# Grouped-query attention with normalisation, transposes and P V two, three and four units behind the scores

### What is the reference?

```python
# x: layer-normalised input; H = 64, HK = 8, HD = 64, WINDOW = 128
q = (x @ Wq.T + bq).reshape(B, S, H, HD).transpose(0, 2, 1, 3)
k = (x @ Wk.T + bk).reshape(B, S, HK, HD).transpose(0, 2, 1, 3)
v = (x @ Wv.T + bv).reshape(B, S, HK, HD).transpose(0, 2, 1, 3)
k = jnp.repeat(k, G, axis=1)
v = jnp.repeat(v, G, axis=1)
scores = jnp.einsum('bhqd,bhkd->bhqk', q, k) * scale
allowed = (qi >= kj) & (qi - kj < WINDOW)
scores = jnp.where(allowed[None, None], scores, neg)
sink = jnp.broadcast_to(sinks[None, :, None, None], (B, H, S, 1))
logits = jnp.concatenate([scores, sink], axis=-1)
probs = jax.nn.softmax(logits, axis=-1)[..., :-1]
o = jnp.einsum('bhqk,bhkd->bhqd', probs, v)
o = o.transpose(0, 2, 1, 3).reshape(B, S, H * HD)
return o @ Wo.T + bo          # added to x; seven more blocks follow
```

### What was edited?

Normalisation follows the scores by two units instead of one, the transposes and the copy of their result by three instead of one, P V by four instead of two. The probabilities P have four buffers instead of three, the statistics eight instead of four, and the other tiles move up behind them. A block of queries then has 68 steps on TensorE and VectorE instead of 66. In the exponentials ScalarE first waits for the maxima alone; the wait for the sink's gap stands behind the four exponentials, ahead of that of the sink.

```diff
@@ -514,18 +514,18 @@
         self.wq = c.sb("s1_wq", 3 * 1024, BF16, o).rearrange("p (s i n) -> p s i n", s=3, i=8)
         self.wo = c.sb("s1_wo", 3 * 1024, BF16, o + 6144).rearrange("p (s j n) -> p s j n", s=3, j=2)
         self.qp = c.sb("s1_q", 2 * 512, BF16, o + 12288).rearrange("p (s t) -> p s t", s=2)
-        self.P = c.sb("s1_p", 3 * 1024, BF16, o + 14336).rearrange(
-            "p (s u n) -> p s u n", s=3, u=4)
-        self.PT = c.sb("s1_pt", 2 * 1024, BF16, o + 20480).rearrange("p (s n) -> p s n", s=2)
...
-        self.st = c.sb("s1_st", 4 * 32, F32, o + 32928).rearrange("p (s k) -> p s k", s=4)
-        assert o + 33440 <= 229368
+        self.P = c.sb("s1_p", 4 * 1024, BF16, o + 14336).rearrange(
+            "p (s u n) -> p s u n", s=4, u=4)
+        self.PT = c.sb("s1_pt", 2 * 1024, BF16, o + 22528).rearrange("p (s n) -> p s n", s=2)
...
+        self.st = c.sb("s1_st", 8 * 32, F32, o + 34976).rearrange("p (s k) -> p s k", s=8)
+        assert o + 36000 <= 229368
         self.s_small = c.sem("s1_small")
         self.s_small_cast = c.sem("small_cast")
         self.s_wkv = c.sem("s1_wkv")
@@ -617,15 +617,15 @@
         self.pe_kv(e)
         for q in range(4):
             self.pe_q(e, 32 * q)
-            for n in range(64 * q, 64 * q + 66):
+            for n in range(64 * q, 64 * q + 68):
                 if n < 64 * q + 64:
                     if n % 2 == 0 and n < 64 * q + 62:
                         self.pe_q(e, n // 2 + 1)
                     self.pe_s(e, n)
-                if 64 * q < n <= 64 * q + 64:
-                    self.pe_t(e, n - 1)
-                if n >= 64 * q + 2:
-                    self.pe_pv(e, n - 2)
+                if 64 * q + 3 <= n < 64 * q + 67:
+                    self.pe_t(e, n - 3)
+                if n >= 64 * q + 4:
+                    self.pe_pv(e, n - 4)
             self.pe_o(e, q)
 
     def pe_kv(self, e):
@@ -690,7 +690,7 @@
             self.wait_ev(e, n - 2)
         for b in range(8):
             i = e.transpose(c.pbf(4 + n % 2)[:, b * 128:(b + 1) * 128],
-                            self.P[:, n % 3, b // 2, (b % 2) * 128:(b % 2 + 1) * 128], c.ident)
+                            self.P[:, n % 4, b // 2, (b % 2) * 128:(b % 2 + 1) * 128], c.ident)
         i.then_inc(self.s_tr, 1)
 
     def wait_ev(self, e, n):
@@ -745,21 +745,21 @@
                 e.tensor_copy(self.V[:, g - 15, :], c.pb[g % 6]).then_inc(self.s_v_ev, 1)
         e.wait_ge(self.s_pool, 2)
         for q in range(4):
-            for n in range(64 * q, 64 * q + 66):
+            for n in range(64 * q, 64 * q + 68):
                 if n < 64 * q + 64:
                     self.dve_max(e, n)
-                if 64 * q < n <= 64 * q + 64:
-                    self.dve_norm(e, n - 1)
-                    if n % 2 == 0:
-                        self.ev_t(e, n - 1)
-                if n >= 64 * q + 2 and n % 2 == 1:
-                    self.dve_o(e, (n - 2) // 2)
+                if 64 * q + 2 <= n < 64 * q + 66:
+                    self.dve_norm(e, n - 2)
+                if 64 * q + 3 <= n < 64 * q + 67 and n % 2 == 0:
+                    self.ev_t(e, n - 3)
+                if n >= 64 * q + 4 and n % 2 == 1:
+                    self.dve_o(e, (n - 4) // 2)
             self.dve_x(e, q)
 
     def dve_max(self, e, n):
-        c, st, j = self.c, self.st[:, n % 4, :], (n % 64) // 2
-        if n >= 4:
-            e.wait_ge(self.s_sexp, n - 3)
+        c, st, j = self.c, self.st[:, n % 8, :], (n % 64) // 2
+        if n >= 8:
+            e.wait_ge(self.s_sexp, n - 7)
         e.wait_ge(self.s_s, n + 1)
         e.reduce_max(st[:, 0:4], c.pp[n % 2].rearrange("p (u n) -> p u n", u=4), axis=AX.X,
                      negate=True).then_inc(self.s_nmax, 1)
@@ -771,7 +771,7 @@
                         ).then_inc(self.s_gap, 1)
 
     def dve_norm(self, e, n):
-        st = self.st[:, n % 4, :]
+        st = self.st[:, n % 8, :]
         e.wait_ge(self.s_exp, 4 * n + 4)
         e.wait_ge(self.s_sexp, n + 1)
         e.tensor_tensor(st[:, 20:24], st[:, 12:16], st[:, 16:20], ALU.add).then_inc(self.s_den, 1)
@@ -779,7 +779,7 @@
         e.reciprocal(st[:, 24:28], st[:, 20:24]).then_inc(self.s_rec, 1)
         e.wait_ge(self.s_rec, n + 1)
         for u in range(4):
-            p = self.P[:, n % 3, u, :]
+            p = self.P[:, n % 4, u, :]
             i = e.tensor_scalar(p, p, st[:, 24 + u:25 + u], None, ALU.mult)
         i.then_inc(self.s_norm, 1)
 
@@ -811,13 +811,13 @@
         c = self.c
         e.wait_ge(self.s_small, 80)
         for q in range(4):
-            for n in range(64 * q, 64 * q + 65):
+            for n in range(64 * q, 64 * q + 67):
                 if n < 64 * q + 64:
                     if n % 2 == 0:
                         self.act_q(e, n // 2)
                     self.act_exp(e, n)
-                if n > 64 * q and n % 2 == 1:
-                    self.ev_t(e, n - 1)
+                if n >= 64 * q + 3 and n % 2 == 1:
+                    self.ev_t(e, n - 3)
 
     def act_q(self, e, i):
         c = self.c
@@ -828,13 +828,14 @@
                      bias=self.bq[:, i % 32:i % 32 + 1]).then_inc(self.s_q_ev, 1)
 
     def act_exp(self, e, n):
-        c, st, j = self.c, self.st[:, n % 4, :], (n % 64) // 2
+        c, st, j = self.c, self.st[:, n % 8, :], (n % 64) // 2
+        e.wait_ge(self.s_max, n + 1)
+        if n >= 4:
+            e.wait_ge(self.s_tr, n - 3)
+        for u in range(4):
+            e.activation(self.P[:, n % 4, u, :], c.pp[n % 2][:, u * 256:(u + 1) * 256], AF.Exp,
+                         bias=st[:, 4 + u:5 + u], accum_out=st[:, 12 + u:13 + u]).then_inc(self.s_exp, 1)
         e.wait_ge(self.s_gap, n + 1)
-        if n >= 3:
-            e.wait_ge(self.s_tr, n - 2)
-        for u in range(4):
-            e.activation(self.P[:, n % 3, u, :], c.pp[n % 2][:, u * 256:(u + 1) * 256], AF.Exp,
-                         bias=st[:, 4 + u:5 + u], accum_out=st[:, 12 + u:13 + u]).then_inc(self.s_exp, 1)
         e.activation(st[:, 16:20], st[:, 8:12], AF.Exp).then_inc(self.s_sexp, 1)
 
 
```

More of the change, by code:

```diff
@@ L516, in __init__ @@
         self.qp = c.sb("s1_q", 2 * 512, BF16, o + 12288).rearrange("p (s t) -> p s t", s=2)
-        self.P = c.sb("s1_p", 3 * 1024, BF16, o + 14336).rearrange(
-            "p (s u n) -> p s u n", s=3, u=4)
-        self.PT = c.sb("s1_pt", 2 * 1024, BF16, o + 20480).rearrange("p (s n) -> p s n", s=2)
[L520 to L526, removed]
-        self.st = c.sb("s1_st", 4 * 32, F32, o + 32928).rearrange("p (s k) -> p s k", s=4)
-        assert o + 33440 <= 229368
+        self.P = c.sb("s1_p", 4 * 1024, BF16, o + 14336).rearrange(
+            "p (s u n) -> p s u n", s=4, u=4)
+        self.PT = c.sb("s1_pt", 2 * 1024, BF16, o + 22528).rearrange("p (s n) -> p s n", s=2)
+        self.bo = c.sb("s1_bo", 1024, F32, o + 26624)
+        self.mask = c.sb("s1_mask", 2 * 512, BF16, o + 30720).rearrange("p (s n) -> p s n", s=2)
+        self.bq = c.sb("s1_bq", 32, F32, o + 32768)
+        self.bk = c.sb("s1_bk", 4, F32, o + 32896)
+        self.sink = c.sb("s1_sink", 128, F32, o + 32928)
+        self.nsink = c.sb("s1_nsink", 128, F32, o + 33440)
+        self.bv = c.sb("s1_bv", 512, BF16, o + 33952)
+        self.st = c.sb("s1_st", 8 * 32, F32, o + 34976).rearrange("p (s k) -> p s k", s=8)
+        assert o + 36000 <= 229368
         self.s_small = c.sem("s1_small")
```

### Where does the old version spend its time?

How to read it: one execution, slowest core, us unless ns; L and a number is a source line. 1 busy time by engine, 2 the same in 40 slices (tenths; PEclk the granted TensorE clock), 3 DMA queues, 4 the chain that set the end, 5 groups by cost and what they waited for, 6 DMA issues and landing times.

```text
span 8499.0 us, 92084 instructions; the slowest of 8 cores (8477.8 to 8499.0 us)
## 1 busy us (share of the span) xinstructions
PE 5545.1 (65%) x30930; PEld 2928.3 (34%) x30930; DVE 3212.1 (38%) x6755; ACT 1987.8 (23%) x4696; POOL 144.7 (2%) x112
## 2 busy tenths in 40 slices
PE   0035556556556555179885555566997679889898
PEld 0012222222222222133342333444344356545664
DVE  0013333332332334422324444455223554543545
ACT  0002322332232322321123343332113210122002
POOL 0010000000000000000000000000002200000000
PEclk9986566557557556589985556667998769999799
DMA  9970001001001002444300000000442001000001
GB/s 121 117 96 15 14 25 40 14 13 51 15 14 50 14 17 88 149 126 133 104 33 1 1 1 1 1 1 9 132 136 68 16 12 38 32 20 11 28 34 60
DMA packets 220357, 393.39 MB, mean 46 GB/s; under 512 B 45920, under 2 KB 144864, under 8 KB 215264
## 3 DMA queue, kind: packets, MB, share of 16 engines
q1 hardware_dynamic: 217440, 328.45, 12.3%
q0 software_dynamic: 2464, 59.05, 6.2%
HBM read 421.34 MB, written 83.89 MB: 59 GB/s over the span
## 4 chain that ended last, share of the span: by engine, by line
PE 61%; DVE 17%; issue 9%; another core or an unknown queue 7%; ACT 3%; DMA 2%; DVEq 1%; ACTq 0%; SPq 0%; POOL 0%; POOLq 0%
PE pp L1849 8%; PE pp L437 6%; PE pp L454 5%; PE pp L662 5%; DVE s_st L764 4%; PE pp L1034 3%; PE pp L1184 3%; PE pp L692 3%; PE pp L1017 3%; PE pp L681 3%; PE pp L677 3%; DVE s_p L783 3%; PE pp L1907 3%; PE pp L887 3%
## 5 line engine op out<-in xcount | busy, mean ns | idle before, releaser
L692 PE MATMUL pp<-ident,s_p 128*128 128x128 bf16 x2048 | 259.0, 306 | 921.1 <-DVE s_p L783 921.1
L836 ACT ACTIVATE s_p<-pp,s_st 128x256 bf16<-128x256 f32 x1024 | 471.6, 473 | 1552.6 <-DVE s_st L770 1552.5
L1034 PE MATMUL pp<-ident,s_p 128*128 128x128 bf16 x2312 | 282.5, 301 | 613.0 <-DVE s_p L1107 611.6
L764 DVE TENSOR_REDUCE s_st<-pp 128x4 f32<-128x1024 f32 x256 | 313.6, 1225 | 966.1 <-PE pp L681 966.1
L1849 PE MATMUL pp<-e_w,xn 128*128 128x384 bf16 x4096 | 670.0, 327 | 1.1 <-DVE r_lg L1739 1.0
L1124 ACT ACTIVATE s_p<-pp,sm 128x1024 bf16<-128x1024 f32 (+7 forms) x408 | 350.6, 862 | 885.6 <-DVE sm L1081 580.0
L692 PEld LDWEIGHTS pp<-ident,s_p 128*128 128x128 bf16 x2048 | 198.3, 138 | 1013.6 <-issue 1013.6
L662 PE MATMUL pp<-xn,s_wq 128*128 128x512 bf16 x1024 | 432.3, 599 | 171.3 <-ACT s_q L827 165.0
L1849 PEld LDWEIGHTS pp<-e_w,xn 128*128 128x128 bf16 x4096 | 401.9, 98 | 268.6 <-issue 5.6
L437 PE MATMUL pp<-xn,f_w 128*128 128x512 bf16 x2048 | 491.0, 383 | 4.8 <-DVE f_t L470 4.8
L198 PE MATMUL pp<-ident,xt 128*128 128x128 bf16 x640 | 71.5, 293 | 641.7 <-DMA X<-xin 524.3
(11 more groups left out here) (229 smaller groups left out, 7711.8 us busy)
## 6 DMA issues: line engine op xcount, KB each, us to landing
f_w<-s2fc SPq DMA_DIRECT2D x128, 512.0 KB, 3.7
f_w<-s2pr SPq DMA_DIRECT2D x128, 512.0 KB, 3.9
s_wq<-b_s_q SPq DMA_DIRECT2D x128, 256.0 KB, 2.7
s_wo<-b_s_o SPq DMA_DIRECT2D x128, 256.0 KB, 2.8
e_w<-b_s_w SPq DMA_DIRECT2D x32, 768.0 KB, 4.3
b_s_w<-s_w POOLq DMA_DIRECT2D x3, 6144.0 KB, 325.5
tn_w<-L_ffn_w_fc SPq DMA_DIRECT2D x16, 1024.0 KB, 5.8
tn_w<-L_ffn_w_proj SPq DMA_DIRECT2D x16, 1024.0 KB, 6.3
```

The costliest lines, as they stand in the source:

```text
L692: i = e.transpose(c.pbf(4 + n % 2)[:, b * 128:(b + 1) * 128], self.P[:, n % 3, b // 2, (b % 2) * 128:(b % 2 + 1) * 128], c.ident)
L764: e.reduce_max(st[:, 0:4], c.pp[n % 2].rearrange("p (u n) -> p u n", u=4), axis=AX.X, negate=True).then_inc(self.s_nmax, 1)
L836: e.activation(self.P[:, n % 3, u, :], c.pp[n % 2][:, u * 256:(u + 1) * 256], AF.Exp, bias=st[:, 4 + u:5 + u], accum_out=st[:, 12 + u:13 + ...
L1034: i = e.transpose(c.pbf(4 + ch % 2)[:, f * 128:(f + 1) * 128], self.P[:, n % 2, k0:k0 + 128], c.ident)
```

### How long did it take before?

| what | value |
|---|---|
| median of three executions | 8658.8 us (8488.61 to 8668.73) |
| the profiled execution's own time | 8500.55 us |
| span of the profiled core (core 4) | 8499.0 us |
| spans of all cores | 8477.8 to 8499.0 us, granted clock 0.747 to 0.75 |
| busy share of the span: TensorE, VectorE, ScalarE | 65%, 38%, 23% |
| the block at hand: first to last query projection | 649.1 to 3204.4 us |
| idle time of TensorE ahead of this block's transposes (L692), ended by VectorE's normalisation (L783) | 921.1 us |

### What was expected?

A chain through all four engines, with none full, was taken to bound each pair: 14.0 us instead of 18.47 over 128 pairs saves 570 us, less 40 for drain, so 8010 us from a median of 8658.8, range 7840 to 8230.

### Did it help?

The kernel now needs 5.1% less time.

The kernel after takes 8109.0 us in the median of four executions (8038.5 to 8184.1). The kernel before, with a fourth execution beside it, takes 8573.7 us in the median. The ratio is taken over the executions in which neither die ended clearly later than the other at a lower granted clock, and is 0.949, with an interval of 0.941 to 0.957: faster by 5.1%. The profiled execution took 8068.95 us.

The account below looks back on a forecast made before the run.

Parts of the forecast that it names:

- The sum of the chain: Grouped-query stage, one pair of units: 3.9, 3.93 and 6.21 us add up to 14.0 us instead of 18.47.
- The gain of the stage: Grouped-query stage: 4.4 us off each of 128 pairs, 570 us, less 40 for drain, about 530 us off.
- the drain: End of each of four blocks: two more units cost about 10 us each time, 40 us in all.
- open term: Clock in the grouped-query stage: if lifted, projection saves another 190 us; if low, scores give 80 us back.
- The total: Whole program: 8010 us expected, 8 times in 10 between 7840 and 8230.
- Faster by over 2%: Whole program: this outcome was given a chance of 0.93.
- The forecast's rival: Grouped-query stage: queues lock anew, pair keeps 18.5 us, only drain is added, program 8700 us; no separate chance given.

### Why was the prediction right?

**The main cause.** The kernel became faster because TensorE's transposes no longer stand in the queue right behind the next scores, where they waited for VectorE's normalisation of the unit just before. The idle time before them fell from 921.1 to 180.7 us, a pair of units from 18.5 to 13.65 us, and the stage from 2574.7 to 1944.3 us. The experiment that isolates it was made on a sister kernel with shorter lags: normalisation one, transposes and copies two and P V three units behind the scores, with the old buffers. With its transposes alone moved back by one unit, the idle time before them rose from 175.5 to 913.6 us, and the stage took 431 us more, 2353.3 instead of 1922.1. The Trainium skill says on the page "TensorE: Matmul & The Clock Gate" (Part 2, "Step-by-step: what each phase is for") that matmuls stay in program order; by that, a transpose that waits holds up all matmuls behind it, and the trace agrees: with the transposes put back TensorE stood 3.71 and 3.56 us before them.

**The sum of the chain.** The forecast made up a pair's time from 3.9 us from maximum to maximum, 3.93 from there to the end of the exponentials, and 6.21 from ScalarE's copy to the next maximum, 14.0 in all. Measured are 3.71, 3.66 (1412.12 to 1415.78) and 6.40 (1415.66 to 1422.06), together 13.65 as the copy overlaps the last exponential by 0.12. So the mechanism was right, and the path is the one foreseen. Two sizes were not. The sum left out ScalarE's reordered wait: with it put back, the 3.66 became 3.92. And from the projection's start to the next maximum it took 4.64 us instead of 4.46.

**The gain of the stage was mis-sized.** At the end of each block of queries the last units still have to run through the engines (the drain), and the forecast charged 10 us for each of the four, for two more steps. From the last maximum of a block to the first of the next the three gaps were 82.2, 78.1 and 78.0 us before and 81.8, 78.1 and 83.2 after: 1.6 us more each in the mean. The larger part is the pair: in the mean of all, it went from 18.6 to 13.6 us, 5.0 less, where one pair before, 18.47, and the sum of 14.0 gave 4.4. So the stage gained 630 us where 530 were forecast.

**The clock was foreseen as an open term, in the wrong places.** The forecast asked whether the projection would rise to the higher level, for as much as 190 us. It did not: in the pairs shown it took 3.35 us after and 3.18 before, at 1.2 GHz for the most part, and behind a pause of TensorE of 4.60 us. What rose were the transposes (1.01 to 0.61 us for eight) and P V (0.65 to 0.42). Over the whole stage the granted clock went from 0.62 to 0.76; TensorE's busy time fell from 1476 to 1175 us, and what it stood idle from 1099 to 770. How much of the 630 us would be left at the old clock isn't shown.

The give-back lay elsewhere, in stages that the change doesn't touch: 4096 expert matmuls took 793.3 instead of 670.0 us, at a granted clock of 0.82 instead of 0.99 in 300 us of that stage. So a span shrank by 432 us where its stage had shrunk by 630. Three executions show that the faster stage doesn't need to cost this. The kernel before with the reordered wait alone, at the old pace, had 645 to 659 us at 0.81 on each core of one die. The sister kernel, just as dense as the new one, had none on any core in an execution of 7829.5 us. And the new kernel itself, in another execution, ended after 7835 to 7851 us on the four cores without such stretches, where the old one needs 8478 to 8499. By these cores the change is worth an estimated 645 us when no core runs at 0.81. Whether the new kernel draws such stretches more often than others stays open: none of its nine executions was free of a lower clock on at least one die, while three of five of the sister kernel were.

**The total** of 8010 us came near the measured 8109.0 in part by luck. The gain of the stage was set too low by 100 us, and no give-back by a third level of the clock, some 200 us, was foreseen; the two errors offset each other. With no core at 0.81 the kernel takes about 7850 us, at the lower edge of the range of 7840 to 8230. Faster by over 2% was right in either case. The forecast's rival was that the engines' queues lock onto each other anew and a pair keeps its 18.5 us. It didn't occur: of the 256 maxima only 128, the first of each pair, waited for TensorE, where 252 had before.

**Parts of the change that did little.** With normalisation one unit behind and the old number of buffers, and only the transposes (two units behind), copies (three) and P V (four) moved, the stage took 2002.5 us. With all of the change but the reordered wait it took 2008.3. So the added buffers, the later normalisation and the third unit of lag of the transposes bring nothing that can be seen. With ScalarE's wait for the maxima instead of the sink's gap it took 1944.3, the last 64 us; the same reordering alone on the kernel before brought 7 of 2575. Where the copies and P V stand matters too: in the sister kernel with its transposes put back, the stage is still 221 us shorter than before.

### What carries over to other kernels?

On an engine that runs its queue in order, look for the instruction that waits longest and ask whose input it waits for: if the input is made in the same step by another engine, put the instruction one step later. Go further only when the trace shows the next wait. A wait that is worth nothing in one order can be on the chain in the next, so small parts are to be weighed again after the large one. When a stage gains more than the program, compare the granted clock of the untouched stages core by core before a reason is sought in the change.

### What did the runs show of the hardware?

The clock has a third level, 0.81, beside 1.2 and 2.4 GHz, in stretches of a few up to some 400 us. In the profiled execution of the kernel after, the clock records of core 0 have such stretches from 5400 to 5585, from 5924 to 6109 and from 7483 to 7706 us, among others, and those of core 2, on the same die, begin such ones at 581, 1105 and 2664 us: the same pattern, about 4819 us apart. In the kernel before with the reordered wait alone such a stretch began at 7007 us on core 0 and at 4006 on core 2, 3001 apart. So they seem to belong to a die, whose pairs of cores run the program shifted by thousands of us; this shift is inferred from the stretches, and wasn't measured by itself. The Trainium skill's page "TensorE: Matmul & The Clock Gate" (Part 1) describes a peak-current limiter that takes a whole die to 13/16 of the clock once three of its cores run dense matmuls. The level and the common stretches agree; that three cores have to run them at the same time is shown by no run here. The Trainium skill's advice there to budget 1.95 GHz for dense matmuls on all cores isn't borne out here: all eight cores of the kernel before ran the first 300 us of the expert stage at 0.99 or 1.00, though, with such a shift, perhaps not at the same time.

The second surprise: a link taken off the chain may come back as a lower clock. With ScalarE's copy off the chain, in the sister kernel, ScalarE's part was 0.62 us shorter, and TensorE's part 0.64 us longer, since the whole projection and the first scores then fell into the lower level. The pair stayed at 13.65 us. The clock records show more of it: from 1150 to 1575 us the clock rose to 2.4 GHz every 13.65 us in either kernel, once a pair and in step with it. With the transposes put back most rises are 17.07 us apart, again the time of a pair (17.04). Whether the pair follows the clock there or the clock the pair isn't shown.
